# Scans that read their decay from PSUM, statistics in batches, weight products on GpSimd, and the closing attention product on VectorE

## What was changed

The text decay rows move from SBUF into the free bank 7 of PSUM and hold one pair of sequences; each text scan becomes two, one for each pair, with the seed as its initial value and a border of zero decay between the two sequences. The statistics of the first layer norm are taken in batches, twelve of sixteen text chunks ahead of the loop, and the means are formed later in each group. Rounding, clamping and products of the 4-bit weights go from DVE to POOL: one matrix before the loop and two after the attention. The quotient on POOL becomes a product on DVE directly behind the reciprocal. One bank holds the attention's output where two did; the maxima of weights 1 and 2 go across partitions together with that of x, and the warm-up matmuls change in number and place.

```diff
-LN1_AHEAD = 6
-
-WARM = (8, 7, 7)
+LN1_BATCHES = ((0, 2), (2, 6), (6, 12), (12, NCH))
+MAGIC = 1.5 * 2.0 ** 23
+
+WARM = (8, 12, 6, 7)
...
-        decay_txt = [cut("BIG", TXTW) for _ in range(CH)]
...
-        wint = cut("WORK", HID).bitcast(I16)
+        wint = WORK[:, used["WORK"] - 4 * SEGW:used["WORK"] - 4 * SEGW + CH * HID]
...
-        K_BANK, V_BANK, R_BANK, T_BANK, T2_BANK, O_BANK = 0, (1, 2), 3, 4, 5, (6, 7)
-        IDLE = 7
+        K_BANK, V_BANK, R_BANK, T_BANK, T2_BANK, O_BANK, DECAY_BANK = 0, (1, 2), 3, 4, 5, 6, 7
+        IDLE = 6
+        DECAY = PSUM[:, DECAY_BANK, :]
+        decay_txt = [DECAY[:, h * 2 * NTXT:(h + 1) * 2 * NTXT] for h in range(CH)]
+
+        def o_bank(c):
+            return T_BANK if c == NALL - 1 else O_BANK
+
+        def t_bank(v):
+            return T2_BANK if v == 1 else T_BANK
...
-            sp.dma_start(raw_ffn[1], wu).then_inc(S["ffn_in1"], 16)
             sp.dma_start(proj_all, proj).then_inc(S["attn_in"], 16)
             load_txt(1)
             load_txt(2)
+            sp.dma_start(raw_ffn[1], wu).then_inc(S["ffn_in1"], 16)
...
+            def rsqrt(k, a, b, names, count):
+                s_ve, s_rs = (S[n] for n in names)
+                pool.wait_ge(s_ve, count)
+                nc.gpsimd.tensor_tensor(rs[k][:, a:b], ve[k][:, a:b], mhalf[:, 0:b - a], ALU.pow).then_inc(s_rs, 1)
+
+            def rsqrt_txt(k):
+                a, b = LN1_BATCHES[k]
+                rsqrt(0, SEQS * a, SEQS * b, ("ve_txt", "rs_txt"), k + 1)
+
+            def rsqrt_out(c):
+                if c >= 2:
+                    pool.wait_ge(S["x2_ready"], SEQS * (c - 1))
+                rsqrt(2 + c % 2, 0, SEQS, ("ve", "rs"), c + 1)
...
+            def weight_integers(n):
+
+                wb, wi = blocks(n)
+                pool.wait_ge(S["wloc"], n + 1)
+                if n:
+                    pool.wait_ge(S["wdeq"], n)
+                nc.gpsimd.tensor_tensor(wi, wb, by_block(brec, n), ALU.mult).then_inc(S["wratio"], 1)
+                pool.wait_ge(S["wratio"], n + 1)
+                nc.gpsimd.tensor_scalar(wint, wint, MAGIC, -MAGIC, ALU.add, ALU.add).then_inc(S["wround"], 1)
+                pool.wait_ge(S["wround"], n + 1)
+                nc.gpsimd.tensor_scalar(wint, wint, WMAX, -WMAX - 1.0, ALU.min, ALU.max).then_inc(S["wint"], 1)
+
+            def weight_products(n):
+                wb, wi = blocks(n)
+                pool.wait_ge(S["wint"], n + 1)
+                pool.wait_ge(S["wscale"], n + 1)
+                nc.gpsimd.tensor_tensor(wb, wi, by_block(bmax, n), ALU.mult).then_inc(S["wdeq"], 1)
...
-            def quotient(v):
-                r = rw[v // CH % 2][v % CH]
-                pool.wait_ge(S["num"], v + 1)
-                pool.wait_ge(S["rec"], v + 1)
-                nc.gpsimd.tensor_tensor(r, r, z[v % 2], ALU.mult).then_inc(S["rw"], 1)
...
-            for e in range(3):
-                rsqrt(e)
+            weight_integers(0)
+            rsqrt_txt(0)
+            rsqrt(1, 0, PX, ("ve_img", "rs_img"), 1)
+            weight_products(0)
+            rsqrt_txt(1)
             for v in range(-3, NV):
-                if v >= 1:
-                    quotient(v - 1)
                 if v >= 0:
                     denominator(v)
                     numerator(v)
                 if 0 <= v + 1 < NV:
                     clamp(v + 1)
-                if v >= 0:
-                    rsqrt(3 + v)
+                if v >= 3:
+                    rsqrt_out(v - 3)
                 if v + 3 < NV:
                     mix(v + 3)
-            quotient(NV - 1)
+                if v == -1:
+                    rsqrt_txt(2)
+                if v == 3:
+                    rsqrt_txt(3)
             for c in range(NV - 3, NALL):
-                rsqrt(c + 6)
+                rsqrt_out(c)
+            for n in range(1, 3):
+                weight_integers(n)
+                weight_products(n)
...
-                g, bank = c // 2, O_BANK[c % 2]
+                g, bank = c // 2, o_bank(c)
                 pe.wait_ge(S["rw"], CH * (g + 1))
-                if c >= 2:
-                    pe.wait_ge(S["h2_ready"], c - 1)
+                if c >= 1 and bank == O_BANK:
+                    pe.wait_ge(S["h2_ready"], c)
...
+                    pe.wait_ge(S["wscale"], 1)
+                    warm_up(WARM[1])
...
-            nc.tensor.transpose(PSUM[0:1, O_BANK[0], 0:P], amax[:, 0:1], ident[:]).then_inc(S["xrow"], 1)
-            warm_up(WARM[1])
-            pe.wait_ge(S["xtop"], 1)
-            nc.tensor.matmul(PSUM[:, O_BANK[0], P:P + 1], ones[:], xtop[:], start=True, stop=True).then_inc(S["xall"], 1)
+            nc.tensor.transpose(PSUM[0:3, O_BANK, 0:P], amax[:, 0:3], ident[:]).then_inc(S["xrow"], 1)
+            pe.wait_ge(S["xdiag"], 1)
+            nc.tensor.matmul(PSUM[:, O_BANK, P:P + 3], ones[:], xdiag[:], start=True, stop=True).then_inc(S["xall"], 1)
+            warm_up(WARM[2], ident, DECAY_BANK)
...
             a4(NV - 4)
             a5(NV - 5)
+            a4(NV - 3)
             a4h(NV - 2)
+            a5(NV - 4)
             a4h(NV - 1)
-            a4(NV - 3)
-            a5(NV - 4)
             a5(NV - 3)
             a4(NV - 2)
+            a4(NV - 1)
             a5(NV - 2)
-            a4(NV - 1)
             a5(NV - 1)
...
+            def spread(k, a, rows, names):
+
+                s_st, s_mv = (S[n] for n in names)
+                taken[names] = taken.get(names, 0) + len(rows)
                 for s, row in enumerate(rows):
-                    taken[0] += 1
-                    nc.vector.bn_stats(st[k][:, a + s, :], row).then_inc(S["st"], 1)
-                dve.wait_ge(S["st"], taken[0])
-                for s in range(a, b):
-                    ins = nc.vector.bn_aggr(mv[k][:, s, :], st[k][:, s, :])
-                ins.then_inc(S["mv"], 1)
-                dve.wait_ge(S["mv"], e + 1)
-                nc.vector.tensor_scalar(ve[k][:, a:b], mv[k][:, a:b, 1], LN_EPS, None, ALU.add).then_inc(S["ve"], 1)
-
-            def negated_means(e):
-                k, a, b = norm_event(e)
-                dve.wait_ge(S["rs"], e + 1)
+                    nc.vector.bn_stats(st[k][:, a + s, :], row).then_inc(s_st, 1)
+                dve.wait_ge(s_st, taken[names])
+                for s in range(len(rows)):
+                    nc.vector.bn_aggr(mv[k][:, a + s, :], st[k][:, a + s, :]).then_inc(s_mv, 1)
+                dve.wait_ge(s_mv, taken[names])
...
+            def s4a(c):
+                dve.wait_ge(S["h2_ready"], c + 1)
+                if c >= 2:
+                    dve.wait_ge(S["x2_ready"], SEQS * (c - 1))
+                spread(2 + c % 2, 0, [h2[c % 4][:, s * C:(s + 1) * C] for s in range(SEQS)], ("st", "mv"))
+                variance(2 + c % 2, 0, SEQS, "ve")
+
+            def s4n(c):
+                negated_means(2 + c % 2, 0, SEQS, "rs", "nm", c + 1)
+
+            def scan(totals, terms, v, kind, s_out):
+
+                h = v % CH
+                if image(v):
+                    nc.vector.tensor_tensor_scan(totals[:, 0:SEGW], decay_img[h], terms[:, 0:SEGW], 0.0, ALU.mult, ALU.add).then_inc(s_out, 1)
+                    return
+                nc.vector.tensor_copy(segments(totals, v)[:, 0:GSEQ:2, 0], seeds[:, kind, h, of_group(v)][:, 0:GSEQ:2])
+                for at in range(0, GSEQ // 2 * PAIRW, PAIRW):
+                    ins = nc.vector.tensor_tensor_scan(totals[:, at + 1:at + 1 + 2 * NTXT], decay_txt[h], terms[:, at + 1:at + 1 + 2 * NTXT],
+                                                       terms[:, at:at + 1], ALU.mult, ALU.add)
+                ins.then_inc(s_out, 1)
...
-                row, width = (decay_img, SEGW) if image(v) else (decay_txt, TXTW)
-                nc.vector.tensor_tensor_scan(Pd[v % 2][:, 0:width], row[v % CH], k[:, 0:width], 0.0, ALU.mult, ALU.add
-                                             ).then_inc(S["pd"], 1)
+                scan(Pd[v % 2], k, v, 0, S["pd"])
...
                 dve.wait_ge(S["den"], v + 1)
                 nc.vector.reciprocal(z[v % 2], z[v % 2]).then_inc(S["rec"], 1)
+                r = rw[v // CH % 2][v % CH]
+                dve.wait_ge(S["rec"], v + 1)
+                dve.wait_ge(S["num"], v + 1)
+                nc.vector.tensor_tensor(r, r, z[v % 2], ALU.mult).then_inc(S["rw"], 1)
...
             nc.vector.memset(warm[:], 0.0).then_inc(S["borders"], 1)
             weight_steps(0)
-            weight_steps(1)
-            weight_max(0)
-            weight_max(1)
             dve.wait_ge(S["txt_in0"], 16)
-            moments(0, text_rows(*LN1_LOADS[0]))
-            weight_units(0)
-            weight_units(1)
-            negated_means(0)
+            text(*LN1_BATCHES[0])
+            text_variance(0)
+            dve.wait_ge(S["wrow"], 1)
+            nc.vector.tensor_reduce(wmax[:], PSUM[0:1, O_BANK, 0:P], AX.X, ALU.max).then_inc(S["wmax"], 1)
 
             dve.wait_ge(S["tok_psum"], PX)
-            moments(1, [PSUM[:, g, 0:C] for g in range(PX)])
```

(188 more changed lines are left out.)

41 lines of the change are left out of this document (11 added, 30 removed).

## What the kernel has to compute

```python
h = concat([patches @ W.T + b + pos_emb, txt], axis=1)      # (32, 144, 256)
x = layernorm(h)
xm = x * time_mix + shift(x) * (1 - time_mix)
k, v, r = xm @ Wk.T, xm @ Wv.T, xm @ Wr.T
k = exp(min(k, 60)); kv = k * v
wkv = first_w * kv + S_prev(kv)        # S[t] = decay * S[t-1] + y[t], decay per channel
wk = eps + first_w * k + S_prev(k)
h = h + (sigmoid(r) * (wkv / wk)) @ Wo.T
x = act_qdq(layernorm(h))              # 16-bit grid, step from the maximum of the whole tensor
up, gate = act_qdq(x @ dq4(w_up).T), act_qdq(x @ dq4(w_gate).T)   # dq4: 4-bit weights, blocks of 32
out = h + act_qdq(act_qdq(gate * sigmoid16(gate)) * up) @ dq4(w_down).T
```

## Baseline

| | |
|---|---|
| time, median of 3 (lowest to highest) | 576.98 us (576.87 to 579.86) |
| profiled execution: time, span | 577.01 us, 575.2 us |
| mean granted TensorE clock | 0.932 |
| busy PE / DVE / ACT / POOL | 489.3 / 464.2 / 334.2 / 163.4 us |
| start of the scan L1058 in three groups in a row | 158.13, 168.85, 179.57 us |
| first gate matmul (L571) | 272.41 us |

### One profiled run, no edit

The page is one execution under the profiler, slowest core; times in us unless marked ns, Lnnn a source line. Parts: engine busy times, 40 slices in busy tenths (PEclk is TensorE's granted clock), DMA queues, the critical chain, the costliest instruction groups (busy, mean ns, idle before and its releaser), DMA issues.

```text
span 575.2 us, 7138 instructions
## 1 busy us (share of the span) xinstructions
PE 489.3 (85%) x2305; PEld 290.0 (50%) x2305; DVE 464.2 (81%) x633; ACT 334.2 (58%) x440; POOL 163.4 (28%) x158
## 2 busy tenths in 40 slices
PE   8538698879888779564999998999999899599997
PEld 6414364446445445353444454344444344488886
DVE  2657798899899999954999989999988998755553
ACT  2056556647656554334555549999869977534340
POOL 0156668876886787440000000000000000000000
PEclk9959878989899898867999999999999899799999
DMA  8800000000000000000000000000000000134343
GB/s 340 360 0 1 1 18 20 37 18 20 36 19 19 19 36 20 18 36 18 2 0 0 0 0 2 0 0 0 1 0 1 0 0 0 37 111 146 125 130 109
DMA packets 11871, 24.46 MB, mean 43 GB/s; under 512 B 1221, under 2 KB 5957, under 8 KB 11466
## 3 DMA queue, kind: packets, MB, share of 16 engines
q1 hardware_dynamic: 11552, 24.12, 11.4%
q10 hardware_dynamic: 298, 0.09, 0.1%
HBM read 14.77 MB, written 9.44 MB: 42 GB/s over the span
## 4 chain that ended last, share of the span: by engine, by line
PE 39%; DVE 36%; POOL 10%; issue 7%; ACT 6%; DMA 1%; POOLq 0%; ACTq 0%; DVEq 0%
PE PSUM L571 20%; PE PSUM L647 12%; DVE WORK L1058 6%; DVE gmax L1236 5%; DVE BIG L1246 5%; DVE st L1022 4%; DVE WORK L1080 4%; POOL BIG L383 3%; POOL rs L353 2%; PE PSUM L440 2%; DVE WORK L1074 2%; POOL WORK L369 2%; POOL BIG L386 1%; ACT WORK L915 1%; DVE xmax L1093 1%
## 5 line engine op out<-in xcount | busy, mean ns | idle before, releaser
L571 PE MATMUL PSUM<-XQ,WT 128*128 (+1 forms) x936 | 206.6, 383 | 11.0 <-ACT WORK L919 4.6
L571 PEld LDWEIGHTS PSUM<-XQ,WT 128*128 128x128 f16 x936 | 91.7, 99 | 125.1 <-issue 11.9
L466 PE MATMUL PSUM<-BIG 128*128 128x512 f32 x216 | 107.5, 634 | 21.4 <-POOL BIG L365 21.4
L466 PEld LDWEIGHTS PSUM<-BIG 128*128 128x128 f32 x216 | 41.3, 201 | 63.6 <-issue 39.2
L647 PE MATMUL PSUM<-WT,XQ 128*128 128x256 f16 x648 | 71.5, 274 | 0.0
L647 PEld LDWEIGHTS PSUM<-WT,XQ 128*128 128x128 f16 x648 | 63.6, 98 | 7.9 <-issue 0.2
L419 POOL PARTITION_ALL_REDUCE tot<-amax x3 | 1.1, 357 | 227.5 <-DVE amax L1158 227.5
L1089 DVE RECIPROCAL BIG<-BIG 128x512 f32<-128x512 f32 x18 | 60.0, 3332 | 0.1
L496 PE MATMUL PSUM<-BIG 128*128 128x256 f32 x144 | 44.6, 439 | 15.9 <-POOL BIG L392 15.9
L829 ACT COPY BIG<-PSUM 128x512 f32 (+1 forms) x54 | 31.5, 584 | 34.5 <-PE PSUM L571 34.5
L944 ACT ACTIVATE WORK<-BIG,sc 128x1536 int16 (+1 forms) x17 | 26.7, 1574 | 33.6 <-DVE XQ L1347 33.6
(11 more groups left out here) (135 smaller groups left out, 788.0 us busy)
## 6 DMA issues: line engine op xcount, KB each, us to landing
h_scratch<-WORK SPq DMA_DIRECT2D x18, 256.0 KB, 2.0
XQ<-h_scratch SPq DMA_DIRECT2D x18, 256.0 KB, 2.6
out<-WORK SPq DMA_DIRECT2D x16, 256.0 KB, 2.2
XQ<-in_txt SPq DMA_DIRECT2D x1, 2560.0 KB, 20.7
BIG<-in_tokx SPq DMA_DIRECT2D x3, 768.0 KB, 6.7
BIG<-in_proj SPq DMA_DIRECT2D x1, 1024.0 KB, 13.1
XQ<-in_txt SPq DMA_DIRECT2D x1, 1024.0 KB, 15.0
BIG<-in_wg SPq DMA_DIRECT2D x1, 768.0 KB, 9.6
```

Of the source, the lines that this page charges most:

```text
L466: last = nc.tensor.matmul(PSUM[:, bank, :], projT[n][:, ih, oh * P:(oh + 1) * P], x[ih], start=(ih == 0), stop=(ih == CH - 1))
L571: last = nc.tensor.matmul(PSUM[:, m, :], wT[a][:, ih, m * P:(m + 1) * P], xq[:, bass.ds(j, 1), 2 * b:2 * b + 2, ih, :].rearrange("p j r t ...
```

## Expected

The prediction took VectorE to bound the attention stage and TensorE the gate stage. About 9 us from groups, 1 from weight work, 3 at the start and 2 at the hand-over took 577 to 562 us, range 554 to 571.

## Timing with the edit

Faster: a run takes 1.5% less time than it did.

The changed kernel takes 569.26 us (median of four runs, 568.13 to 570.11), the kernel before 577.48 us beside it. The ratio is 0.9849, 95% interval 0.9815 to 0.9883: faster, by 1.2 to 1.9%. The profiled execution has a span of 567.5 us against 575.2, at a mean granted clock of 0.937 against 0.932.

A forecast was written before the change was run, and what follows sets the result against it.

The forecast's parts named there:

- 0.3 us a group off late groups and 0.9 us off early ones: Attention loop, sixteen channel groups: net saving per group on VectorE, about 9 us in all.
- the first scan: Attention groups: 2.06 us beside POOL's quotient, expected about 1.25 us with the decay in PSUM, saving 0.85.
- copies, starts and the second scan: Attention groups on VectorE: two seed copies and two extra scan starts would add together about 0.5 us.
- 1 more for weight work: VectorE: weight work leaving this engine would give 1 us beyond the groups' saving.
- The 0.7 us wait goes: Attention groups: VectorE's wait for POOL's inverse root ahead of the first scan, about 0.7 us, disappears as means come later.
- The product on VectorE: Attention groups: the product coming to VectorE would cost about 0.7 us, like the PSUM one of equal size.
- TensorE has some 10 us of work a group, so it would stop a larger gain: Attention groups: some 10 us of TensorE work per group was claimed to limit the saving.
- The gate stage is bound by TensorE, so POOL's later weight work hides: Gate stage: TensorE sets the pace, so POOL's later weight work was claimed to hide there.
- the new order at the hand-over: Hand-over to the gate product: the 3.0 us warm-up moved behind the broadcast of the maximum frees 2 us net.
- Start: Start of the kernel: a warm PE and fewer waits would give 3 us.
- the sum of 15 us: Whole kernel: all forecast savings together, taking 577 us to 562 us.
- The strongest case named for a slower kernel: Attention groups: product 2 us, scans 2.1 us, each group about 0.5 us longer; about 586 us; slower given chance 0.05.

## Review

### Why the prediction was right

The main cause of the gain is that the scans no longer wait for GpSimd's products, because their decay comes from PSUM: with the decay rows put back into SBUF and all else kept, the kernel took 578.6 us instead of 569.3, 1.0034 of the time before. In that run the rest of the change, taken together, gave about nothing: an earlier start (4.6 us by the two traces) and fewer statistics in the loop, which no run isolates, stand against three costs that the change brought, each priced below by a run.

- **Groups: the size was right, its terms only in part.** The prediction took 0.3 us a group off late groups and 0.9 us off early ones. Before, groups took 10.72 and 11.31 us; after, 10.38 us. That the long scan waited for GpSimd, and that PSUM ends this, was right and was shown by the run with the decay in SBUF: 2.32 us for a pair beside GpSimd's mix, 1.38 alone. But the prediction named the quotient as the product beside it. It is the mix: in that run GpSimd had no quotient, and the pair was as long. The terms, in one late group (from the reciprocal at 164.53 us before, at 155.84 us after): the first scan gave 0.8 us (said 0.85), the product cost 0.6 (said 0.7), copies, starts and the second scan 0.3 (said 0.5), and the wait of 0.7 us gave nothing. The sum came out only because of a term that the prediction did not have: the variance of two columns took 0.68 us beside GpSimd's denominator sum and takes 0.17 us now. So the agreement within a late group is in part luck.
- **How many groups: too high.** It counted 9 us, and 1 more for weight work, over sixteen groups; between the first and the last text reciprocal the two traces differ by 4.8 us. The second text group took 12.93 us instead of 10.73: part of the text statistics still stand in the loop, a copy of four columns took 1.15 us for 0.17, and a step of the weight preparation now falls there, with a wait of 0.92 us for ScalarE. The last group of before took only 8.91 us, since it had no wait ahead of its first scan and no mix beside it; the changed kernel takes 10.33 us there, 1.4 us more.
- **"The 0.7 us wait goes": only in name.** The idle time went, but the operation that had waited now starts beside GpSimd's denominator product and takes 0.85 us for 0.15. Moving it behind the statistics, and nothing else, brought 559.0 us (span 559.3 for 567.5).
- **The product on VectorE: a loss in itself.** The prediction priced it at 0.7 us a group and did not ask what it would be to leave it on GpSimd. With the product put back there and the scans still reading PSUM, the kernel took 553.5 us, groups 9.05 us. VectorE is the busy engine (17.72 of 18.12 us in two such groups); GpSimd has room for it. Of the 1.33 us a group, about 0.7 is the mean's wait, as moving the mean alone shows, and 0.6 the product, if the two costs add.
- **"TensorE has some 10 us of work a group, so it would stop a larger gain": wrong.** In the 9.05 us groups TensorE is busy 17.51 us in two groups, under 8.8 us each.
- **"The gate stage is bound by TensorE, so POOL's later weight work hides": wrong.** The work starts before the hand-over ends and made two tiny VectorE operations take 2.73 and 3.52 us on the chain; instead of gaining 2 us there, the kernel lost 1.1. With that work left out it took 561.3 us, with 23.7 us from the last text reciprocal to the first gate matmul where the kernel before takes 27.8 and the changed one 28.9. So without it the new order at the hand-over gives 4 us where 2 were forecast, and the work beside it costs 5. Inside the gate stage it does hide in the changed kernel (76.3 us from the first gate matmul to the first up matmul, before and after), but not all of it fits there. Started only behind the hand-over, it gave 571.3 us: the gate product then started 7.4 us earlier, but VectorE's pieces of x, which TensorE needs, took 2.8 to 3.0 us for 0.4 to 0.7, and the stage took 83.4 us.
- **Start: better than said,** 4.6 us for 3. GpSimd's mix of the first image group starts at 33.17 us instead of 37.54, and the first four projection matmuls take 1.95 us behind the warm-up, at a granted clock of 1.00, the upper level (2.4 GHz); before, they took 3.58 us at 0.54, close to the lower level (1.2 GHz), after 4.2 us in which TensorE had no work. This is read from the two traces; no run isolates it.

So the sum of 15 us fell short by 7: about 5 in the loop and 3 at the hand-over, less 1.6 better at the start, and 0.6 later on. The measured gain is little more than half of the forecast one, and the time lies near the slow end of the range (569.3 of 554 to 571).

The strongest case named for a slower kernel did not come: it needed scans of 2.1 us and a product of 2 us, and measured were 1.38 us for a pair and 0.73. The run with the decay in SBUF shows how near its first half was, at 1.0034 of the time before.

### What to carry to other kernels

Where VectorE and GpSimd both work from SBUF, look at each VectorE operation with two SBUF inputs, and each small copy, for a duration above its own elsewhere in the same trace: here operations of 0.15 to 0.17 us took 0.85, 2.7 and 3.5 us, and the wait is inside the busy time, not in the idle column. Put one input in PSUM, or put in that place an operation that the same trace shows undisturbed beside GpSimd, as the statistics here (0.74 us for two in either place); a single input alone is no safe sign, as the copy of two columns has only one. And price a move to the fuller engine against leaving the work where it is. Large GpSimd work "in the slack" of a TensorE-bound stage is not free when VectorE feeds that stage.

### What the runs showed of the hardware that was not expected

- A copy of two columns took 3.52 us and a 48-column scaling 4.80 us beside GpSimd's `tensor_scalar` of 128x1536, 0.17 and 0.25 us without (the scaling in the run that started the weight work behind the hand-over).
- The wait runs both ways: beside a scan that started first, GpSimd's product took 1.55 us for 1.18.
- A small shift decides it: the same `tensor_scalar` of 128x48 took 1.18 us when it started 0.14 us behind a GpSimd product, and 0.19 us when it started 0.02 us ahead of it.
- That GpSimd pass over 1536 f32 columns with two additions takes 5.38 us, the clamp of the same size (minimum and maximum) 1.47 us. From the changed kernel's timeline:

```profile
253.59 5.38 POOL L377 TENSOR_SCALAR WORK<-WORK 128x1536 f32<-128x1536 f32 x1
...
259.05 1.47 POOL L379 TENSOR_SCALAR WORK<-WORK 128x1536 f32<-128x1536 f32 x1
```

Why the first takes so much longer was not tried.
